# One unit of the first convolution between the third and the fourth graph product

## Chip, core and metric

The kernel runs on one core of a Trainium2 chip. The metric is device time in microseconds (us), the median of several runs. A core has five engines that run side by side and wait for each other by semaphores: TensorE (PE, matrix products, with its weight loads as PEld), VectorE (DVE), ScalarE (ACT), GpSimd (POOL) and SyncE (SP, which issues the transfers here). Sixteen DMA engines carry out the transfers and also bring the engines their instructions.

## What is computed

A block of a graph network on x of shape (48, 256, 128, 17): 48 samples, 256 channels, 128 time steps, 17 joints. Cut to what matters:

```python
xm = x.mean(axis=2)
def subset(Ai, c1w, c1b, c2w, c2b, c3w, c3b, rw, rb):      # three of them
    inp = conv1x1(rw, rb, x)                                # the first convolution
    m = tanh((c1w @ xm + c1b)[:, :, :, None] - (c2w @ xm + c2b)[:, :, None, :])
    Af = (c3w @ m + c3b) * alpha[0] + Ai                    # a 17 x 17 graph for each channel
    return einsum('ncuv,nctv->nctu', Af, inp)               # the graph product
y = relu(gbn_s * sum_of_subsets + gbn_b + x)
outs = [two branches: 1x1 convolution, relu, 5 taps over time (dilation 1, 2)]
outs += [1x1 convolution, relu, max over 3 time steps], [1x1 convolution]
return relu(concatenate(outs) + x)
```

## The kernel before

**Stages.** Three samples are in work at a time, in three stages. The first convolution of sample n + 1 (s1, into ps_inp, two banks in turn) is cut into 36 units: 6 chunks of 3 joints by 6 blocks of 128 output channels. A unit is 6 matmuls of 128x384 (high and low parts of x and of the weights: lines 780, 781, 782). ScalarE or VectorE takes each unit out (take_s1), and SyncE writes it to a scratch in HBM (write_inp).

The graph product of sample n comes in 8 pieces e = 0 to 7 (s2, line 838). SyncE reads a piece back from the scratch, with channels in another order, into one of three places of inpT (read_inp, line 339, 1.0 MB). A piece is 32 matmuls in the program, of 52 rows by 17 columns, for 16 channels in each half of the channels. They are fp32 and stand as 64 in the trace. Even pieces go into the banks ps_tr, odd ones into ps_c. ScalarE and VectorE copy the banks into yT (take_s2, lines 479 and 671).

The tail of sample n - 1 turns y back, splits it into high and low parts, and runs the later convolutions: s3 into ps_h and ps_m (6 matmuls of 128x272 each), conv into ps_c (9 matmuls).

**Order.** Nothing is scheduled by a tool. A step is one pass over 36 slots q = 0 to 35, and tables at the top of the file say in which slot each piece of work stands on each engine: S2_AT the slots of the eight graph products on PE, S2_OUT those of the copies, READ_AT those of the reads. The tail's tables run on to slot 61, and slot s of them is slot s - 36 of the step. Within a slot PE does its unit of s1 first, then topologies, the graph product, the projections, and then the tail's s3 and conv. The slots have no meaning in time beyond this order: each engine runs through its own list and waits only for semaphores.

The list is a loop over three samples in one body (the buffers go round by three), with two steps written out ahead of it and some behind it, so that a place in the body comes back every third sample.

**Names.** tr_taken and odd_taken count the copies of even and odd pieces and let PE write the banks again; tr_full and odd_full tell that a piece is through, and read_inp waits for them, because the read for e goes where e - 3 was. s1_taken lets PE write a bank of ps_inp again. odd_before and convs_before count the entries of the tables that a wait of ps_c has to allow for; odd_before looks at the odd pieces alone.

Of the kernel before, what the change touches and what calls it, by code (L numbers as in the profile page):

```python
# [63 lines left out]

TOP_AT = (0, 2, 2, 5, 9)
TOP_OUT = (1, 2, 2, 5, 9)
S2_AT = (11, 12, 15, 15, 21, 21, 24, 27)
S2_OUT = (12, 12, 16, 16, 21, 22, 27, 27)
PROJ_AT = 27
TANH_AT = 28  # L70
# [28 lines left out]
def at(slots, q):  # L99

    return [i for i, s in enumerate(slots) if s == q]
# [23 lines left out]
def build(nc, x, rw, c12, c3, atop, ind, w3, w2, rows_in, vecs_in, out):  # L125
# [5 lines left out]
    with ctx:  # L131
# [134 lines left out]
        def odd_before(q):  # L266

            return sum(s <= q for s in S2_AT[1::2])

# [508 lines left out]
        def _(pe):  # L778
# [29 lines left out]
            def topologies(n, j):  # L808
                if j == 0:
                    pe.wait_ge(tanh_ready, n + 1)  # L810
                if some(n * TRB + tr_top(j)):
                    pe.wait_ge(tr_taken[j % 2], n * TRB + tr_top(j))
                for uu in range(min(UPG, V - j * UPG)):
                    u = j * UPG + uu
                    for c in range(2):
                        ins = nc.tensor.matmul(ps_tr[j % 2][HB * c:HB * c + KC, uu * P:(uu + 1) * P],  # L816
                                               mbd[:, u * KC:(u + 1) * KC], c3T[:, c * P:(c + 1) * P],
                                               start=True, stop=True)
                ins.then_inc(tr_full[j % 2], 1)

            def s2(n, h, r, e, q):
                count, slot = eighth(h, r, e)
                banks, full = (ps_c, odd_full) if e % 2 else (ps_tr, tr_full)
                for cb in range(CB):
                    if e % 2 == 0:

                        pe.wait_ge(tr_taken[cb], n * TRB + TR_S2 + e // 2)
                        continue
                    if some(n * (NE // 2) + e // 2):
                        pe.wait_ge(odd_taken[cb], n * (NE // 2) + e // 2)  # L830
                    if some((n - 1) * NW + convs_before(q, cb)):
                        pe.wait_ge(conv_added[cb], (n - 1) * NW + convs_before(q, cb))
                pe.wait_ge(inpT_loaded[slot], count * 16 + 16)
                pe.sem_inc(graph_begun, 1)
                for i in range(4):
                    for g in range(4):
                        for cb in range(CB):
                            ins = nc.tensor.matmul(banks[cb][QW * g:QW * g + V, i * T:(i + 1) * T],  # L838
                                                   top[HB * cb:HB * cb + KC, :, QW * g + 4 * e + i],
                                                   inpT[HB * cb:HB * cb + KC, slot, 4 * g + i, :],  # L840
                                                   start=True, stop=True)
                            if i == 3 and g == 3:
                                ins.then_inc(full[cb], 1)
# [30 lines left out]
            def step(n, h, r, head, tail, ahead, more):  # L874
                for q in range(NU):
                    if ahead:
                        s1(n + 1, q)
                    for j in at(TOP_AT, q) if head else ():
                        topologies(n, j)
                    for e in at(S2_AT, q) if head else ():  # L880
                        s2(n, h, r, e, q)
# [79 lines left out]
```

## Time and profile before

| | us |
|---|---|
| median of 3 runs | 3755.7 |
| lowest and highest | 3753.86, 3760.28 |
| profiled execution, whole | 3775.28 |
| profiled execution, span | 3773.5 |
| PE busy in it | 3576.0 |
| VectorE, ScalarE, GpSimd busy | 2777.7, 2539.8, 1325.1 |

The profile is of one execution of its own, and its times are from the start of its span. A row of a timeline gives the start, the length, the engine, the line, what is written and read, the shape and how many instructions are merged, and in brackets how long the engine was idle before and what ended it. "issue" stands where no semaphore in the profile explains the idle time. Matmuls overlap, so the step from one start to the next is what one costs, and not its length.

### The profile page before, as it was taken

To read this page: it belongs to the slowest core of one execution; us is meant where nothing else is said; L and a number is where in the kernel's file an instruction comes from. 1 tells how busy PE (TensorE), PEld (TensorE's weight loads), DVE (VectorE), ACT (ScalarE), POOL (GpSimd) and SP (SyncE) were. 2 spreads that over 40 slices of the span, in tenths; PEclk is the share of its full clock that TensorE was granted. 3 is DMA by queue.
4 is the path that set the end of the run, shared out by engine and by line. 5 is a ranking of instruction groups with operands and counts; after the bars stand their busy time and mean duration, and the time that the engine had idled before them with its cause. 6 is when DMAs were issued, how large, how long until landed. Compare 5 with 4: busy or idle time off the path is not lost.

```text
span 3773.5 us, 113936 instructions
## 1 busy us (share of the span) xinstructions
PE 3576.0 (95%) x45792; PEld 3301.4 (87%) x45792; DVE 2777.7 (74%) x4591; ACT 2539.8 (67%) x4705; POOL 1325.1 (35%) x1012
## 2 busy tenths in 40 slices
PE   5999999999999999999999999999999999999996
PEld 5899888888898889989898988988989898898985
DVE  3677776777777777777777777777678777777777
ACT  3666666666766766776666766766667667676664
POOL 2343333333343333433343334333333343333430
PEclk9999999999999999999999999999999999999998
DMA  7887888777887878878887888878878888788873
GB/s 246 255 266 242 252 269 253 251 238 245 274 267 246 251 246 277 265 239 263 267 267 229 266 273 259 250 245 273 266 246 255 251 284 255 245 259 267 267 228 104
DMA packets 928622, 952.65 MB, mean 252 GB/s; under 512 B 20294, under 2 KB 657195, under 8 KB 928048
## 3 DMA queue, kind: packets, MB, share of 16 engines
q1 hardware_dynamic: 928048, 944.72, 79.9%
q8 instruction: 394, 6.46, 0.6%
q14 instruction: 180, 1.47, 0.1%
HBM read 511.71 MB, written 432.93 MB: 250 GB/s over the span
## 4 chain that ended last, share of the span: by engine, by line
PE 83%; DVE 8%; issue 5%; DMA 1%; ACT 1%; SPq 1%; POOL 0%; DVEq 0%; ACTq 0%; POOLq 0%
PE ps_inp L780 15%; PE ps_inp L782 13%; PE ps_inp L781 13%; PE ps_tr L838 5%; PE ps_c L838 5%; PE ps_tr L816 4%; PE ps_c L780 4%; PE ps_c L782 4%; PE ps_c L781 4%; PE ps_h L780 3%; PE ps_m L780 3%; PE ps_m L782 2%; PE ps_m L781 2%; PE ps_h L782 2%; PE ps_h L781 2%
## 5 line engine op out<-in xcount | busy, mean ns | idle before, releaser
L780 PE MATMUL ps_inp<-x_high,rw_high 128*128 128x384 f32 (+1 forms) x3456 | 1181.9, 342 | 67.8 <-POOL x_low L405 33.3
L461 ACT ACTIVATE inp<-ps_inp,derived 128x384 f32<-128x384 f32 (+1 forms) x1152 | 643.6, 565 | 779.5 <-PE ps_inp L782 772.6
L782 PE MATMUL ps_inp<-x_high,rw_low 128*128 128x384 f32 (+1 forms) x3456 | 1139.4, 330 | 0.0
L781 PE MATMUL ps_inp<-x_low,rw_high 128*128 128x384 f32 (+1 forms) x3456 | 1138.9, 330 | 0.0
L405 POOL TENSOR_TENSOR x_low<-x,x_high 128x768 fp32r<-128x768 f32 (+1 forms) x288 | 626.2, 2174 | 821.4 <-ACT x_high L452 821.2
L423 POOL TENSOR_TENSOR h_low<-h,h_high 128x272 fp32r<-128x272 f32 x384 | 258.0, 672 | 1602.8 <-DVE h_high L704 1602.8
L780 PEld LDWEIGHTS ps_inp<-x_high,rw_high 128*128 128x128 f32 x3456 | 655.8, 190 | 147.1 <-issue 113.0
L781 PEld LDWEIGHTS ps_inp<-x_low,rw_high 128*128 128x128 f32 x3456 | 657.9, 190 | 0.0
L782 PEld LDWEIGHTS ps_inp<-x_high,rw_low 128*128 128x128 f32 x3456 | 656.0, 190 | 0.0
L509 ACT ACTIVATE h<-ps_h,derived 64x136 f32<-64x136 f32 x1536 | 566.5, 369 | 111.3 <-PE ps_h L782 95.9
L654 DVE TENSOR_SCALAR inp<-ps_inp,derived 128x384 f32<-128x384 f32 (+1 forms) x576 | 335.9, 583 | 353.5 <-PE ps_inp L782 341.4
L739 DVE TENSOR_TENSOR x<-ps_c,x 64x374 f32<-64x374 f32 (+1 forms) x576 | 307.3, 533 | 302.2 <-PE ps_c L782 293.8
L685 DVE STREAM_TRANSPOSE z<-yT 128x512 f32<-128x512 f32 x768 | 497.1, 684 | 1.8 <-DVE yT L671 0.2
L452 ACT ACTIVATE x_high<-x 128x768 fp32r<-128x768 f32 (+1 forms) x288 | 436.1, 1514 | 69.2 <-issue 21.6
L418 POOL TENSOR_TENSOR x_sum<-x_sum,x 128x544 f32<-128x544 f32 x288 | 392.7, 1364 | 11.6
L697 DVE SCALAR_TENSOR_TENSOR y_low<-z,y_high 128x544 fp32r<-128x544 f32 x384 | 307.7, 821 | 0.8 <-ACT y_high L497 0.7
L692 DVE TENSOR_TENSOR z<-z,x 128x544 f32<-128x544 f32 x384 | 303.3, 810 | 4.9
L780 PE MATMUL ps_c<-h_high,w_high 128*128 128x374 f32 (+1 forms) x864 | 293.2, 339 | 7.9 <-POOL h_low L423 7.1
L782 PE MATMUL ps_c<-h_high,w_low 128*128 128x374 f32 (+1 forms) x864 | 288.0, 333 | 5.4 <-issue 5.2
L781 PE MATMUL ps_c<-h_low,w_high 128*128 128x374 f32 (+1 forms) x864 | 287.6, 333 | 0.0
L780 PE MATMUL ps_h<-y_high,w_high 128*128 128x272 f32 x768 | 236.8, 308 | 46.3 <-ACT h L509 24.3
L838 PE MATMUL ps_c<-inpT,top 52*17 52x128 f32 x12288 | 234.2, 276 | 49.0 <-issue 42.6
(66 smaller groups left out, 5855.5 us busy)
## 6 DMA issues: line engine op xcount, KB each, us to landing
inpT<-inp_by_row SPq DMA_DIRECT2D x384, 1024.0 KB, 9.0
inp_by_row<-inp SPq DMA_DIRECT2D x480, 576.0 KB, 5.5
x<-in_x SPq DMA_DIRECT2D x96, 748.0 KB, 9.0
out<-x SPq DMA_DIRECT2D x96, 748.0 KB, 4.0
inp_by_row<-inp SPq DMA_DIRECT2D x96, 384.0 KB, 3.5
x<-in_x SPq DMA_DIRECT2D x48, 680.0 KB, 4.8
out<-x SPq DMA_DIRECT2D x48, 680.0 KB, 3.8
inp_by_row<-yT SPq DMA_DIRECT2D x6, 832.0 KB, 8.4
```

The costliest lines, as they stand in the source:

```text
L405: nc.gpsimd.tensor_tensor(chunk(xl[k % 2], k), by_joint(r, k), chunk(xh[k % 2], k).bitcast(F32), ALU.subtract).then_inc(xl_ready, 1)
L418: nc.gpsimd.tensor_tensor(acc[:, :, :], first, xb[r][:, :, (i + 1) * ACC:(i + 2) * ACC], ALU.add).then_inc(acc_step, 1)
L452: nc.scalar.activation(chunk(xh[k % 2], k), by_joint(r, k), ACT.Copy).then_inc(xh_ready, 1)
L461: nc.scalar.activation(staged(k, b), ps_s[q % 2][:, 0:vs * T].rearrange("c (v t) -> c v t", t=T), ACT.Identity, bias=der[:, D_IN + b:D_IN ...
L509: ins = nc.scalar.activation(in_rows(hf[k % 2][e * CH:(e + 1) * CH, br, :], br), steps_of(ps_h[rows, 0:YW], br, e), ACT.Relu, bias=der[row ...
L654: nc.vector.tensor_scalar(staged(k, b), ps_s[q % 2][:, 0:vs * T].rearrange("c (v t) -> c v t", t=T), der[:, D_IN + b:D_IN + b + 1], None, ...
L685: ins = nc.vector.transpose(z[k % 2][:, cb, :, :], yT[:, cb, k * TS:(k + 1) * TS, :])
L697: nc.vector.scalar_tensor_tensor(yl[k % 2][:, :, :].rearrange("c b (t u) -> c (b t) u", u=V), z[k % 2][:, :, :, 0:V].rearrange("c b t u -> ...
L780: nc.tensor.matmul(out, w[0], a[0], start=first, stop=False)
L781: nc.tensor.matmul(out, w[0], a[1], start=False, stop=False)
L782: return nc.tensor.matmul(out, w[1], a[0], start=False, stop=last)
L838: ins = nc.tensor.matmul(banks[cb][QW * g:QW * g + V, i * T:(i + 1) * T], top[HB * cb:HB * cb + KC, :, QW * g + 4 * e + i], inpT[HB * cb:H ...
```

## The change

One number of S2_AT goes from 15 to 14: the third product, e = 2, stands behind the unit of slot 14.

```diff
 TOP_AT = (0, 2, 2, 5, 9)
 TOP_OUT = (1, 2, 2, 5, 9)
-S2_AT = (11, 12, 15, 15, 21, 21, 24, 27)
+S2_AT = (11, 12, 14, 15, 21, 21, 24, 27)
 S2_OUT = (12, 12, 16, 16, 21, 22, 27, 27)
```

PE alone gets another order. Its list in slots 14 and 15, before. The rows of lines 780 to 782 between the first and the last of a group are left out; ps_h is the tail's s3, ps_inp the unit.

```order
L782 MATMUL ps_inp<-x_high,rw_low 128x384
L780 MATMUL ps_h<-y_high,w_high 128x272 [waits hf_ready,y_split]
...
L780 MATMUL ps_inp<-x_high,rw_high 128x384 [waits s1_taken1]
...
L838 MATMUL ps_tr<-inpT,top 17x128 [waits inpT_loaded1,tr_taken0,tr_taken1]
L838 MATMUL ps_tr<-inpT,top 17x128 x31
L838 MATMUL ps_c<-inpT,top 17x128 [waits conv_added1,inpT_loaded2,odd_taken1,odd_taken0,conv_added0]
L838 MATMUL ps_c<-inpT,top 17x128 x31
L780 MATMUL ps_m<-y_high,w_high 128x272 [waits p_added,mf_ready]
```

The same place of the changed kernel:

```order
L782 MATMUL ps_inp<-x_high,rw_low 128x384
L838 MATMUL ps_tr<-inpT,top 17x128 [waits inpT_loaded1,tr_taken0,tr_taken1]
L838 MATMUL ps_tr<-inpT,top 17x128 x31
L780 MATMUL ps_h<-y_high,w_high 128x272 [waits hf_ready,y_split]
...
L780 MATMUL ps_inp<-x_high,rw_high 128x384 [waits s1_taken1]
...
L838 MATMUL ps_c<-inpT,top 17x128 [waits conv_added1,inpT_loaded2,odd_taken1,odd_taken0,conv_added0]
L838 MATMUL ps_c<-inpT,top 17x128 x31
L780 MATMUL ps_m<-y_high,w_high 128x272 [waits p_added,mf_ready]
```

The product e = 2 (ps_tr) moves ahead of the tail's ps_h of slot 14 (6 matmuls) and of the unit of slot 15 (6 matmuls). These twelve stand between the products now, and each wait moves with its matmul. Where there is no tail yet, the unit alone stands there.

SyncE's list is the same in both kernels. Around slot 15, with the read for e = 5 (the row that waits for tr_full1, which product e = 2 sets) and the read for e = 6 (odd_full1, set by e = 3):

```order
L321 DMA inp_by_row<-inp 128x9x128 [waits s1_taken1,s1_taken0]
L339 DMA inpT<-inp_by_row 128x4x512 [waits tr_full1]
L339 DMA inpT<-inp_by_row 128x4x512 [waits odd_full1]
L321 DMA inp_by_row<-inp 128x9x128 [waits s1_taken1,s1_taken0]
L345 DMA out<-x 128x2x748 [waits outB_done,outA_done]
```

Nothing moved in it; what its reads wait for comes at another time.

## Rows read from the trace of the kernel before

**Rows 1.** Page, busy time by engine, and the chain that ended last.

```profile
PE 3576.0 (95%) x45792; PEld 3301.4 (87%) x45792; DVE 2777.7 (74%) x4591; ACT 2539.8 (67%) x4705; POOL 1325.1 (35%) x1012
...
PE 83%; DVE 8%; issue 5%; DMA 1%; ACT 1%; SPq 1%; POOL 0%; DVEq 0%; ACTq 0%; POOLq 0%
```

**Rows 2.** Waits of PE: who for whom, us in total, times, longest us.

```profile
PE ps_c L838 <- issue: 42.6, 25, 3.6
...
PE ps_c L838 <- DMA inpT<-inp_by_row: 3.7, 1, 3.7
PE ps_c L838 <- DVE x L739: 2.2, 3, 1.1
```

**Rows 3.** Timeline of PE, five stops inside the fourth product.

```profile
329.77 1.22 PE L838 MATMUL ps_c<-inpT,top 52*17 52x128 f32 x33 [2.33 <-issue]
...
409.86 0.42 PE L838 MATMUL ps_c<-inpT,top 52*17 52x128 f32 x7 [1.20 <-issue]
...
486.95 1.10 PE L838 MATMUL ps_c<-inpT,top 52*17 52x128 f32 x58 [0.78 <-issue]
...
2639.24 0.70 PE L838 MATMUL ps_c<-inpT,top 52*17 52x128 f32 x33 [2.33 <-issue]
...
3400.78 0.42 PE L838 MATMUL ps_c<-inpT,top 52*17 52x128 f32 x7 [1.45 <-issue]
```

**Rows 4.** Page, DMA queue, kind: packets, MB, share of 16 engines.

```profile
q8 instruction: 394, 6.46, 0.6%
```

**Rows 5.** The same view, window 1567.0 to 1567.1 us.

```profile
q8 instruction: 1, 0.02, 65.8%
```

**Rows 6.** Timeline of PE, slots 14 and 15 of sample 19.

```profile
1563.91 0.34 PE L782 MATMUL ps_inp<-x_high,rw_low 128*128 128x384 f32 x1
...
1565.19 0.34 PE L782 MATMUL ps_inp<-x_high,rw_low 128*128 128x384 f32 x1
...
1565.71 0.34 PE L782 MATMUL ps_inp<-x_high,rw_low 128*128 128x384 f32 x1
1565.98 1.16 PE L838 MATMUL ps_tr<-inpT,top 52*17 52x128 f32 x64
...
1569.38 0.42 PE L838 MATMUL ps_c<-inpT,top 52*17 52x128 f32 x7 [1.21 <-issue]
```

**Rows 7.** Timeline of PE, slot 15 of sample 20, without a stop.

```profile
1644.19 0.34 PE L782 MATMUL ps_inp<-x_high,rw_low 128*128 128x384 f32 x1
1644.46 1.16 PE L838 MATMUL ps_tr<-inpT,top 52*17 52x128 f32 x64
1645.55 1.15 PE L838 MATMUL ps_c<-inpT,top 52*17 52x128 f32 x64
...
1646.86 0.29 PE L781 MATMUL ps_m<-y_low,w_high 128*128 128x272 f32 x1
```

**Rows 8.** Timeline of PE, around product e = 0 in slot 11.

```profile
1553.64 0.34 PE L782 MATMUL ps_inp<-x_high,rw_low 128*128 128x384 f32 x1
...
1555.23 0.29 PE L781 MATMUL ps_h<-y_low,w_high 128*128 128x272 f32 x1
```

**Rows 9.** DMA queues, window 2317.0 to 2317.5 us.

```profile
q8 instruction: 1, 0.02, 13.8%
```

**Rows 10.** Timeline of PE, product e = 0 of sample 29.

```profile
2317.87 1.16 PE L838 MATMUL ps_tr<-inpT,top 52*17 52x128 f32 x64
```

**Rows 11.** Timeline of ScalarE, units 15 and 16 of sample 20.

```profile
1645.12 0.56 ACT L461 ACTIVATE inp<-ps_inp,derived 128x384 f32<-128x384 f32 x1
...
1648.74 0.58 ACT L461 ACTIVATE inp<-ps_inp,derived 128x384 f32<-128x384 f32 x1 [0.71 <-PE ps_inp L782]
```

**Rows 12.** Timeline of SyncE, window 1567 to 1568 us.

```profile
1567.21 0.53 SPq L339 DMA_DIRECT2D inpT<-inp_by_row  x1
```

**Rows 13.** DMA packets, window 1559 to 1567 us.

```profile
DMA packets 1408, 2.72 MB, mean 340 GB/s; under 512 B 49, under 2 KB 249, under 8 KB 1408
```

## The prediction

> **What bounds the kernel now.** I read the page first: TensorE (PE) is busy for 95% of the span, and the chain of work that ended last is PE for 83% [rows 1]. So a microsecond counts if PE executes or waits for it. Next the waits of PE, sorted by total: its longest single cause is "issue" in front of the graph product's matmuls into ps_c, 42.6 us in 25 idle times, a wait that no semaphore explains [rows 2]. The timeline says where. In slot 15 the third product (ps_tr) and the fourth (ps_c) stand back to back, and in 22 samples PE stops inside the fourth, always in front of its 32nd, 58th or 7th matmul. (Samples count from 0 to 47.) Which one it is goes with the place of the sample in the loop of three: samples 3, 6, 9... (kind A) stop after 31 matmuls, 7 of them, 13.6 us in all; samples 4, 7, 10... (kind B) after 57, all 14, 23.3 us; kind C once after 6, 0.8 us. [rows 3] has the first and the last of A and of B, and the one of C; together 37.7 us, and 37.7 of the 42.6 us are these (the other three idle times come to 4.9 us).
>
> A fixed place in the program, and no semaphore: PE has run out of instructions. The queue named "instruction" moved 394 packets and 6.46 MB, so 16 KB in one [rows 4]. I count the program: a row of 128x384 or 128x272 is two instructions (a weight load and a matmul), a row of L838 is four (64 matmuls traced for 32 rows). From A's place to B's place is 2048, which is 8 times 256, and every place where PE stops is one of the same grid of 256. So a packet holds 256 instructions, and PE stops where a new packet begins and has not come. In sample 19 (B) the packet moves within 1567.0 to 1567.1 us [rows 5], and PE goes on at 1569.38 [rows 6].
>
> **What the change adds.** It moves 128 instructions (product e = 2) ahead of 24 others, ps_h of slot 14 and the unit of slot 15. No instruction is added or removed. What it adds is one more turn from wide matmuls to the product and back. A clean pair, sample 20, from the start of the last matmul before it to that of the second one behind it: 1644.19 to 1646.86, 2.67 us [rows 7]. A normal step of that kind would be 0.17 + 0.13 = 0.30, so the pair costs 2.37. A product alone, slot 11, with the same neighbours as e = 2 will have: 1553.64 to 1555.23, 1.59 us [rows 8], less 0.30 is 1.29. Two alone are 2.58, so the change adds 0.21 us a sample. 48 samples: 10.1 us, if nothing hides it.
>
> **What hides it.** Where PE stops anyway for a packet that comes at its own time, 0.21 us more work in front of the stop only shortens the stop. That is so in 7 + 14 + 1 samples. In sample 0 the fourth product waits 3.7 us for its data [rows 2], and in the last one for VectorE, which hide it too. 24 samples remain: 24 x 0.21 = **5.0 us**. Without that cover it is 10.1; the least is 0.
>
> **Does a packet come earlier?** This decides the sign. In A the packet's grid place before the stop lies in front of unit 14, in C two slots earlier: the change reorders instructions between two grid places, their sum is the same, and so is the time from the one to the other. In B the earlier grid place is touched: before, it lies 4 instructions into the unit of slot 15, after, 15 into product e = 2. PE reaches it 1565.19 - 1563.91 = 1.28 us behind the last matmul of unit 14 now [rows 6], and would after 0.27 (the step into a product, 1565.98 behind 1565.71) + 7 x 0.017 (a product's pace, 64 matmuls from 1644.46 to 1645.55) = 0.39. If fetching starts when PE executes that place, B gains 0.89 us 14 times, 12.5 us. But fetching is ahead of execution: in sample 29, slot 11, the grid place is 17 matmuls into the product that starts at 2317.87, and its packet moved before 2317.5 [rows 9, 10]. The request is thus made at least 38 instructions ahead of execution (34 in the product, and the two matmuls with their loads that 0.4 us hold). In B the place lies 30 behind the start of unit 14 (12 of the unit, 2 waits, 12 of ps_h, 4), so there it is made before unit 14 starts, in front of everything that moves. So I take 0 for this gain, by [rows 9, 10], and keep 12.5 as the other end.
>
> The sentence of the Trainium skill that bears on this is in "Runtime: NRT & Kernel Launch", section "Instruction fetch mechanics": the sequencer fetches the next 16 KiB page while it executes the current one, and the crossing is mostly hidden. Here 37.7 us are not hidden, so the row decides. By the page's rule nothing would shrink to cover the new turns, and the sum would be 10.1 us, 3766.
>
> **What else moves.** ScalarE, VectorE, GpSimd and SyncE keep their order of instructions, but three of them get their input at other times. ScalarE: unit 15 and ps_h come about 1.3 us later. It takes unit 15 at 1645.12 now, about 0.6 us after PE is through with it, then works on and idles 0.71 us for unit 16 [rows 11]. After, it starts some 0.8 us later and the pause is used up; unit 16 comes 0.2 later too. Nothing on the path; if that cover is short by 0.1 us, unit 18 is the next to want that bank, two units on. VectorE waits for e = 2 and for e = 3 in turn and does as before. SyncE: the read for e = 5 waits only for product e = 2, so it goes out about 1.8 us earlier (1567.21 now [rows 12]; e = 2 starts at 1563.91 + 0.27 = 1564.18 in place of 1565.98), 1.0 MB. Queued behind it: the x load or the read for e = 6, which wait for later things anyway. The DMA engines move 340 GB/s there without a lull [rows 13], so this fills no gap, and what it can do to the instruction packets is the rival on the slow side.
>
> **Forecast: 3755.7 + 5.0 = 3760.7, said as 3761.** The sum is made against the profiled execution, span 3773.5 us and 3775.3 with what lies around it; that is 19.6 us above the median of the runs, so it may stop more often than they do. With fewer stops there is less cover: at most 10.1 us. Main range 3756 to 3766. Chance 0.55.
>
> **Rival 1, the stops go.** If 24 other instructions (1.8 us of work) between the products give the packet time, all 37.7 us leave and nothing covers the turns: 3755.7 - 37.7 + 10.1 = 3728. For it: each of the 22 stops is in the second of a pair, and the mean, 1.7 us, is about what is put between. Against: the 1.8 us came in front of the pair before, inside the same 256 instructions. It needs a request that is made behind the grid place, at e = 2. Chance 0.10.
>
> **Rival 2, only B gains.** The request is made when PE executes the grid place: 3755.7 - 12.5 + 5.0 = 3748.2. For it: B's packet in sample 19 moves right when e = 2 ends. Against: [rows 9, 10]. Chance 0.13.
>
> **Rival 3, slower: the packet gets behind the read for e = 5.** That read was issued at 1567.21, just after the packet moved (1567.0 to 1567.1); 1.8 us earlier it is ahead. 1.0 MB at 340 GB/s is 3.1 us; a packet with half of that in front comes 1.5 us later, and in A and B 21 stops would be longer by as much: 31.5 us on top of the forecast, 3792; with a quarter in front 3776. It decides only where the packet is not yet in an engine's list at 1565.4. Against: the read for e = 4 is still moving then, so the engines have a list either way, and by [rows 9, 10] the packet was asked for before. Chance 0.15.
>
> **Rival 4, the change does not do what it says.** The order of instructions shows the unit between the products in every sample, so its chance is under 0.01. The remaining 0.07 is for shifts I can't name, such as kind A's stops, which come in 7 of 15 samples: three more or fewer are 6 us.
>
> **How the numbers follow.** A measurement here can tell about 0.2%, 7.5 us. Below 3748.2 lie rival 1, most of rival 2 and a little of the rest: 0.22. Above 3763.2 lie rival 3 and the part of the forecast with less cover: 0.31. The rest, 0.47, is within. The range leaves out rival 1 whole and the part of rival 3 with more than a quarter of the read in front: 3740 to 3780.
>
> **What would show it.** In slot 15: the step from unit 14 to e = 2 of 0.27 us, ps_h 1.1 us behind it, unit 15 between the products. PE's issue waits in front of ps_c go from 42.6 us to 42.6 - 22 x 0.21, about 38; kind B stops again after 57 matmuls, by 1.0 to 2.1 us. If that row falls under 25 us, rivals 1 or 2 are right; if it is over 55, rival 3 is. ScalarE's pause before unit 16 goes from 0.7 to about 0. The forecast is wrong if the product alone costs less than 0.1 or more than 0.3 us over its share of a pair, or if the request for instructions depends on what stands in the last 20 instructions before the place.

## The result, and the profile after

| | before | changed |
|---|---|---|
| median, us | 3753.7 (6 runs) | 3717.7 (6 runs) |
| profiled execution, us | 3775.3 | 3710.9 |
| its span | 3773.5 | 3709.1 |

The ratio is 0.9905, with a 95% interval of 0.9883 to 0.9926: 36 us faster, where 5 us slower was forecast. It is below the range (3740 to 3780) and near rival 1, which had a chance of 0.10.

The page of the changed kernel, busy time by engine and the chain that ended last (before: [rows 1]):

```profile
PE 3556.3 (96%) x45792; PEld 3276.6 (88%) x45792; DVE 2769.4 (75%) x4591; ACT 2540.9 (69%) x4705; POOL 1328.5 (36%) x1012
...
PE 84%; DVE 7%; issue 4%; DMA 1%; ACT 1%; SPq 1%; POOL 0%; DVEq 0%; ACTq 0%; POOLq 0%
```

The waits of PE after (who for whom, us in total, times, longest us; before: [rows 2]):

```profile
PE ps_inp L780 <- issue: 27.6, 13, 2.7
...
PE ps_c L838 <- issue: 5.1, 6, 3.4
...
PE ps_c L838 <- DMA inpT<-inp_by_row: 2.5, 1, 2.5
```

The issue wait in front of the graph product falls from 42.6 to 5.1 us, where 38 was forecast: the stops are gone. The span is 64.4 us shorter. 37.5 of them are that row, 19.7 are PE's busy time (3576.0 to 3556.3), and the last 7 are spread over smaller waits. The two profiled executions differ by more than the medians do, so these shares say where the time came from, and the 36 us say how much it is.

Slot 15 of sample 19 after, the place of [rows 6]:

```profile
1527.42 0.34 PE L782 MATMUL ps_inp<-x_high,rw_low 128*128 128x384 f32 x1
1527.69 1.16 PE L838 MATMUL ps_tr<-inpT,top 52*17 52x128 f32 x64
1528.78 0.39 PE L780 MATMUL ps_h<-y_high,w_high 128*128 128x272 f32 x1
1529.01 0.29 PE L781 MATMUL ps_h<-y_low,w_high 128*128 128x272 f32 x1
...
1530.50 0.34 PE L782 MATMUL ps_inp<-x_high,rw_low 128*128 128x384 f32 x1
1530.77 1.16 PE L838 MATMUL ps_c<-inpT,top 52*17 52x128 f32 x64
1531.86 0.39 PE L780 MATMUL ps_m<-y_high,w_high 128*128 128x272 f32 x1
1532.09 0.29 PE L781 MATMUL ps_m<-y_low,w_high 128*128 128x272 f32 x1
```

The fourth product runs its 64 matmuls in one piece. Each product alone takes 1.59 us from the last wide matmul before it to the second behind it (1527.42 to 1529.01, 1530.50 to 1532.09), as in slot 11 [rows 8].

**The busy time.** The prediction counted a stop at its own length. The timeline of the kernel before shows what follows one, here the first of [rows 3]. The same unit of work runs at two paces:

```profile
332.44 0.52 PE L780 MATMUL ps_inp<-x_high,rw_high 128*128 128x384 f32 x1
332.76 0.52 PE L781 MATMUL ps_inp<-x_low,rw_high 128*128 128x384 f32 x1
...
337.14 0.34 PE L782 MATMUL ps_inp<-x_high,rw_low 128*128 128x384 f32 x1
337.31 0.34 PE L780 MATMUL ps_inp<-x_high,rw_high 128*128 128x384 f32 x1
```

A step costs 0.32 us first, and 0.17 later. The stretches of the same window (start and end, length, then busy us and count of PE, PEld, DVE, ACT, POOL, then PE's granted clock, DMA share, GB/s):

```profile
326.00:329.00 3.00, 1.44 (x87) 0.93 (x65) 0.77 (x2) 2.94 (x7) 2.93 (x2) 1.00 1.07 360
329.80:331.00 1.20, 1.20 (x34) 0.79 (x33) 0.00 (x0) 0.00 (x0) 1.20 (x2) 0.50 0.99 315
331.00:333.00 2.00, 2.00 (x8) 2.00 (x9) 1.01 (x2) 0.00 (x0) 0.50 (x1) 0.50 0.87 270
333.00:335.00 2.00, 2.00 (x8) 2.00 (x8) 0.13 (x1) 0.40 (x1) 0.00 (x0) 0.50 0.95 290
335.00:337.00 2.00, 2.00 (x10) 2.00 (x10) 0.02 (x1) 1.52 (x4) 0.00 (x0) 0.67 0.55 213
337.00:339.00 2.00, 2.00 (x13) 2.00 (x12) 1.08 (x2) 0.97 (x2) 0.00 (x0) 1.00 0.01 4
```

PE stood still for 2.33 us and came back at 0.50, that is 1.2 GHz, for some 6.5 us (329.8 to about 336.3). Half of that, some 3 us, is lost on top of the 2.33. The mean granted clock of the whole run says the same:

```profile
core 0: 3773.5 us, clock 0.985
```

and of the changed kernel:

```profile
core 0: 3709.1 us, clock 0.991
```

A share of 0.015 of 3773.5 is 57 us lost to the lower level, 0.009 of 3709.1 is 33: 23 us less (the third decimal is worth 2 us either way). Not every stop is followed by the lower level: 9 of the 22 are, for 37.5 us in all, in which 18.8 us are lost. A stop of 1.45 us was among the nine, one of 2.61 us was not.

With the turns added (below, 10 us) PE's busy time should fall by 13, and fell by 19.7. The 6 or 7 us between are what a stop costs beside its idle time. In sample 19 the second matmul behind the pair is

```profile
1569.95 0.29 PE L781 MATMUL ps_m<-y_low,w_high 128*128 128x272 f32 x1
```

From 1565.71 [rows 6] that is 4.24 us, where the clean pair of [rows 7] took 2.67. It is 1.57 more, and the bracket shows 1.21 of it as idle time. The other stops at full clock cost 0.30 to 0.38 us beside theirs too, and 22 times 0.3 is 6.6 us.

### The profile page after: what moved, and what is told of

Read it like the earlier page. It is cut to its first block, busy times and chain, and to the rows that moved or that the text cites. A ratio compares the mean times of both kernels' runs of the same rounds, so it can differ in the third digit from the quotient of the medians.

```text
span 3709.1 us, 113936 instructions
## 1 busy us (share of the span) xinstructions
PE 3556.3 (96%) x45792; PEld 3276.6 (88%) x45792; DVE 2769.4 (75%) x4591; ACT 2540.9 (69%) x4705; POOL 1328.5 (36%) x1012
## 4 chain that ended last, share of the span: by engine, by line
PE 84%; DVE 7%; issue 4%; DMA 1%; ACT 1%; SPq 1%; POOL 0%; DVEq 0%; ACTq 0%; POOLq 0%
PE ps_inp L780 15%; PE ps_inp L782 14%; PE ps_inp L781 14%; PE ps_tr L838 5%; PE ps_c L838 4%; PE ps_tr L816 4%; PE ps_c L780 4%; PE ps_c L782 4%; PE ps_c L781 4%; PE ps_h L780 3%; PE ps_m L780 3%; PE ps_h L782 2%; PE ps_h L781 2%; PE ps_m L782 2%; PE ps_m L781 2%
## 5 line engine op out<-in xcount | busy, mean ns | idle before, releaser
L697 DVE SCALAR_TENSOR_TENSOR y_low<-z,y_high 128x544 fp32r<-128x544 f32 x384 | 298.7, 798 | 0.8 <-ACT y_high L497 0.7
L497 ACT ACTIVATE y_high<-z 128x544 fp32r<-128x544 f32 x384 | 247.3, 665 | 30.6 <-DVE z L692 27.4
```

## The experiments

All ratios are to the kernel before, run beside them. "Place" is where a packet of 256 instructions ends and the next begins.

### Which side of the pair moves, and the read for e = 5

**x1**, the fourth product later instead of the third earlier:

```diff
-S2_AT = (11, 12, 15, 15, 21, 21, 24, 27)
+S2_AT = (11, 12, 15, 16, 21, 21, 24, 27)
```

> The third product stays where it was, the fourth goes behind the unit of slot 16: the pair is broken from its other side. Two units and the tail's work of slot 15 stand between the two products. Theory S (separation): PE stopped because two products stood back to back, and the packet for a place in the second one comes only when the first is through. Then the stops in the fourth go here as well: the issue waits in front of ps_c fall from 42.6 to under 8 us, PE's busy time falls by some 20 us, and the median is 3718, within 8, as in the changed kernel. Theory R (the read for e = 5, which the change brings forward by 1.8 us, is what helps): the read is not brought forward here, so the stops stay, and the median is 3750 to 3766. Theory G (luck of the grid of 256 instructions): no instruction in front of the fourth product moves but by 24 to 30 places, the place in kind B is the 22nd of 32 rows in place of the 28th: it gives no reason for fewer stops, so 3750 to 3766 again.

Measured 3762.1 us, ratio 1.0001 (0.9983 to 1.002). PE's waits:

```profile
PE ps_c L780 <- DVE yT L671: 39.2, 47, 0.9
...
PE ps_c L838 <- issue: 6.9, 9, 2.4
```

The stops went, 42.6 to 6.9 us, with the third product and the read where they were. So the time missed the forecast of theory S and the row met it: a new wait took the gain. The convolution of slot 16 writes ps_c and now waits for VectorE to copy the fourth product out, 47 times by 0.8 us. The fourth product starts 4.4 us behind the third here, 1.1 before, so PE comes to the place in it some 3 us later, while the packet comes when it did. To part the pair on this side costs what it brings.

**x2**, both in slot 14, as a pair:

```diff
-S2_AT = (11, 12, 15, 15, 21, 21, 24, 27)
+S2_AT = (11, 12, 14, 14, 21, 21, 24, 27)
```

> Both products stand in slot 14: the third is as early as in the changed kernel, and the pair stays a pair. The grid of 256 now falls in kind A on row 23 of the fourth product, in C on row 10 of it, in B on row 4 of the third (of 32 each). Theory S with the place: stops stay in kind A (late in the second product, as B's were, so nearly all of 15, about 1.5 us each) and come in some of C; those of B go, since a place in the first product of a pair has its packet. So about 20 to 25 us of stops, issue waits before ps_c 20 to 32 us, median 3725 to 3745. Theory R (the earlier read, or the earlier third product, is enough): no stops, 3710 to 3725. Theory that any pair stops in every kind: 40 us of stops, 3750 to 3765.

Measured 3794.1 us, ratio 1.0078 (1.0062 to 1.0095), some 50 us above what theory S had.

```profile
PE ps_c L838 <- DVE x L739: 61.0, 47, 1.5
...
PE ps_c L838 <- issue: 6.6, 5, 3.3
```

Here the fourth product waits 1.3 us for VectorE before it starts, 61 us that the forecast did not have. That wait parts the pair as instructions would: 3 stops of kind A are left inside the fourth product in the loop (2.9 us), and one of kind C (0.4). Mean clock 0.992: waits of 1.3 us, 47 of them, cost no clock.

**x3**, the changed kernel with the read for e = 5 held back:

```diff
-            def read_inp(n, h, r, e):
+            def read_inp(n, h, r, e, ahead=True):
...
+                if e == 5 and ahead:
+                    sp.wait_ge(s1_full[1], (n + 1) * (NU // 2) + 8)
...
```

> The changed kernel, with SyncE's read for e = 5 held back until PE is through with unit 15, so that it goes out about 1.3 us later than in the changed kernel, near where it went out before. Theory S: the read has no part in it; no stops in the fourth product, the median is that of the changed kernel, 3718 within 6. Theory R: the earlier read is what keeps the packets in time (or the DMA engines less filled at the place); then the stops come back, at least 20 of the 37 us, and the median is 3740 or more. If the later read is late for product e = 5 in slot 21, that shows as a wait of PE for inpT, and up to 1 us a sample, 3718 to 3766, is then that wait and not the stops.

Measured 3728.7 us, ratio 0.9903 (0.9886 to 0.992), the changed kernel's 0.9905. In sample 19 the read goes out 3.2 us behind the start of the third product instead of 1.2. So the earlier read has no part in the gain that could be told from noise; 1.9 us of stops are left in the fourth product, where the changed kernel has 1.1.

### Where the grid of 256 falls

Idle instructions on PE ahead of the loop move every place in it, and nothing else:

```diff
+            for _ in range(128):
+                pe.sem_inc(graph_begun, 1)
             pe.wait_ge(setup_done, 1)
```

> The kernel before, with 128 instructions that do nothing (an increment of a semaphore that nobody waits for) on PE ahead of the loop, so that the grid of 256 falls 128 instructions earlier in the loop. In slot 15 the places now fall in the third product in kinds A and C (rows 17 and 4) and B (row 29); in slot 21, the other pair, they fall on row 7 (C) and 19 (A) of the sixth product, and in B on its very end. Theory S with the place: the stops of slot 15 go, since places in the first of a pair have their packets, and stops come in slot 21 in A (half of 15, as A's before, about 1.9 us each) and a few in C: 10 to 20 us in place of 37.7, and a median of 3715 to 3735. Theory P (a stop belongs to slot 15, because of the DMA traffic or the waits there, wherever the grid falls): the stops stay in slot 15, now in the third product, and the median stays at 3750 to 3760. 128 instructions more cost under 3 us once.

x4 measured 3807.3 us, ratio 1.0101 (1.0078 to 1.0124). The stops left slot 15 and came to the other pair, in slot 21, as theory S with the place had it, but in kind B, at the pair's last row, 14 times in the loop. The one of sample 19:

```profile
1583.27 0.40 PE L838 MATMUL ps_c<-inpT,top 52*17 52x128 f32 x1 [2.59 <-issue]
```

and its waits in all:

```profile
PE ps_inp L780 <- issue: 55.4, 27, 4.2
PE ps_c L838 <- issue: 37.8, 15, 3.1
```

The stop at the start of the loop grew too, from 29.3 to 45.3 us, and 10 us came right behind slot 15's pair in kind C. Those I had not expected, and the time missed by 70.

> The changed kernel with the grid of 256 moved by 128 idle instructions ahead of the loop (as x4 for the kernel before). Theory L (length between places): crossing a place asks for the next packet; it moves 1 to 3 us later and PE can use it about 1.4 us behind that, so PE stops wherever its work from one place to the next is shorter than about 4 us, whatever stands there. By it the change is worth only what it lengthens. Here the pair in slot 21 lies between two places in kind B, 1.9 us of work, and is untouched: its 15 stops of 2.3 to 3.4 us stay, 38 us. In slot 15, kind C, the change stretches the shortest piece from 2.4 to 4.7 us, so that the 14 stops of 0.8 to 1.1 us in front of the second unit behind the pair go, about 13 us, with 0 to 10 us of clock. So 3807 less 13 to 23, 3784 to 3794, and slower than the kernel before. Theory S (the pair in slot 15 is the bad place, and parting it gains what it gained): 3807 less 36, 3771.

y1, the changed kernel plus 128: 3811.1 us, ratio 1.0137 (1.0101 to 1.0172). No stop stood in the fourth product, and the change brought nothing. The forecast of theory L, 13 to 23 us less than x4, missed: of C's stops, 10.1 us in x4, 6.3 stay.

> The kernel before, with 224 idle instructions ahead of the loop; both pairs stay pairs. The shortest pieces between places become 3.2 us (kind B, place at row 14 before the end of the pair in slot 15 or just behind it) and 3.5 us (kind A, row 24 of the fourth product); all others are 4.6 us or more. In the kernel before they are 2.5, 4.1 and 4.4. Theory L: stops of 0 to 1.5 us in A and B, 10 to 25 us in all in place of 37.7, and hardly any longer than 1.5 us, so less time at the low clock: 3730 to 3750, faster than before with nothing changed but the place. Theory S: the fourth product stops in A and B as before, with the place in it in kind A still and for B behind it: 3750 to 3766.

y2 measured 3790.2 us, ratio 1.0075 (1.0046 to 1.0104), issue waits before ps_c:

```profile
PE ps_c L838 <- issue: 43.5, 26, 3.6
```

Theory L missed: A stopped 14 times in the fourth product, 25.5 us, and C 5 times, 8.6 us.

> The changed kernel with 224 idle instructions: shortest pieces 3.65 us (kind A, slot 15) and then 5.0 us and more; in the changed kernel itself they are 3.8, 4.2 and 4.4. Theory L: about as many stops as the changed kernel or a few less, 3705 to 3722, so within 0.3% of it. Theory S: no pair in slot 15, no stops, the same 3718 within 6, so this run only tells L from a third view, that any shift of the grid costs (x4's 42 us): 3745 or more.

y4, the changed kernel plus 224: 3752.9 us, ratio 0.9988 (0.9966 to 1.0009).

```profile
PE ps_c L838 <- issue: 8.0, 13, 2.1
```

A's place has as much work in front of it as in y2, about 3.6 us from the place before, and yet 25.5 us of stops became 0.4. So the length between places alone does not decide, which sinks theory L as I had it. The packets of A tell why: counted from the last matmul of unit 14, they start at 3.4 us in y2 and at 1.5 us in y4 (medians of the loop's samples). What brings them forward stands under "What holds the request back". Both +224 kernels are some 35 us above their twins at 0, 24 us of it as waits of PE in front of ps_h (69.7 in y2, 46.1 before). Why these grow is open.

> The kernel before, 64 idle instructions ahead of the loop. Places: slot 15, row 13 (B) and row 0 (A) of the fourth product, row 20 of the third (C); slot 21, row 23 of the sixth product (C), fifth product (A, B). Theory S with the place: stops in B (the place before lies 74 instructions ahead of the third product, as it did 62 ahead in A of the kernel before: about half of them, 2 us each, 15 us), few in A, and all 14 in C of slot 21, 1.8 to 2.5 us each, 25 to 35 us. Sum 40 to 50 us, median 3755 to 3785. Theory L (length between places alone): B of slot 15 has more than 6.5 us and doesn't stop, nor does C of slot 21 with 4.6 us; the shortest is 3.05 us behind slot 21's pair in A, 14 stops of 1 us or more: 15 us in all, 3735.

> The changed kernel with the same 64. Theory S with the place: what the change is worth is what stops in the fourth product, here those of B of slot 15, and those of slot 21 stay: z3 less 15 to 25 us (stops and the clock behind them). If the change were worth 36 us wherever the grid falls, z3 less 36; by theory L nothing, the same as z3.

z3 measured 3733.6 us, ratio 0.9927 (0.9898 to 0.9956); z4 3721.7, 0.9905 (0.9888 to 0.9921). In z3 B stops 11 times in the fourth product, 14.2 us (8 of the stops make up 13.7 of them), about as theory S had it; C's stops in slot 21 did not come, and the ones that theory L had behind slot 21's pair did (18.1 us, 14 times, and 16.8 in z4). Both were right in part.

The four positions side by side, in us; the stops are those of the loop:

| idle instructions | stops in the fourth product, before | changed | median, before | changed |
|---|---|---|---|---|
| 0 | 37.7 | 1.1 | 3753.7 | 3717.7 |
| 64 | 14.8 | 1.2 | 3733.6 | 3721.7 |
| 128 | 0 | 0 | 3807.3 | 3811.1 |
| 224 | 34.1 | 2.1 | 3790.2 | 3752.9 |

By the medians the change is worth 36, 12, -4 and 37 us. By the ratios, each to the kernel before run beside it, it is 36, 8, -14 and 33. It brings about what stood still inside the fourth product, and nothing where nothing did. (At 64 and 128 the intervals of the two kernels overlap; at 64 the changed kernel has 4.9 us of stops in the third product that the other has not.) The grid alone is worth more than the change: the kernel before spans 3733.6 to 3807.3.

### Half of the parting, and parting where nothing stops

**z1**: the third product behind ps_h of slot 14, so that the unit of slot 15 alone is between:

```diff
                     for e in at(S2_AT, q) if head else ():
-                        s2(n, h, r, e, q)
+                        if e != 2:
+                            s2(n, h, r, e, q)
...
+                    if head and q == S2_AT[2]:
+                        s2(n, h, r, 2, q)
```

> The third product stands behind ps_h of slot 14 instead of ahead of it, so only the unit of slot 15 (6 matmuls, about 0.9 us with its turn 1.1) is between the products, half of what the change puts there. The places fall as in the changed kernel, in B on row 28 and in A on row 16 of the fourth product. Theory S: in slot 15 PE has its packet about 2.7 us behind the end of the third product (1.0 to the place and a stop of 1.7 in B of the kernel before); 1.1 us more work leaves stops of about 0.6 in B (8 us) and up to 0.9 in A (3 to 6 us); none is as long as 1.5 us, so the half-clock stretches behind them go. Issue waits before ps_c 15 to 25 us, median 3722 to 3735. If a stop were a matter of yes or no, of standing back to back, the stops are gone whole: 3718. If it needs both groups between: 3745 or more.

Measured 3750.7 us, ratio 0.9985 (0.9967 to 1.0003).

```profile
PE ps_c L838 <- issue: 26.2, 21, 3.4
```

B stops 14 times by 1.2 us (1.7 before), A 6 times by 1.1. The stops shrink and don't vanish: it is not enough that the two products no longer stand back to back. The unit that is between them now stood in front of both before, so what PE does from the earlier place of B to the later one has grown by one turn alone, 0.2 us. And the packet does not come forward as in the changed kernel. The packets of B start 3.25 us behind the last matmul of unit 14 on average, 3.50 in the kernel before and 1.74 in the changed one. The turn and the 0.25 us together are the 0.5 us by which the stops shrank. The gain was smaller than I had it.

**z2**: the changed kernel with slot 21's pair parted as well, S2_AT = (11, 12, 14, 15, 20, 21, 24, 27).

> The changed kernel with the pair of slot 21 parted too, by one unit, no shift of the grid. In the kernel before and in the changed one that pair shows no stop, since its places lie in the fifth product or in front of it. So nothing is to be won, and what is added is one more turn: the run measures the price that the prediction gave a turn, 0.21 us times 48 = 10 us. Theory S: changed kernel plus 0 to 10 us, 3718 to 3728. If parting a pair gained by itself (without a place in its second product), below 3710.

Measured 3722.7 us, ratio 0.9909 (0.9892 to 0.9925), PE busy:

```profile
PE 3566.9 (96%) x45792; PEld 3273.4 (88%) x45792; DVE 2785.5 (75%) x4591; ACT 2543.9 (68%) x4705; POOL 1331.3 (36%) x1012
```

Busy time is 10.6 us above the changed kernel's 3556.3 at the same mean clock of 0.991: 48 x 0.22. The price of a turn, 0.21, was right.

**y3**: the same with 128 idle instructions, where slot 21 does stop.

> The kernel of y1 with the pair of slot 21 parted too (the fifth product one slot earlier). Theory L: the piece of 1.9 us in kind B becomes about 3.7 us, so the 15 stops of 2.3 to 3.4 us (38 us) shrink to 0 to 1 us each, and the half-clock stretches that follow them go: y1 less 35 to 55 us, 3730 to 3755. A stop that is the fetching's own and doesn't depend on the work between the places would stay: y1's time. If the parting itself costs (one more turn, 0.21 us), 10 us more.

Measured 3780.8 us, ratio 1.0069 (1.0045 to 1.0093), 30 us below y1. The 14 stops shrink from 32.2 to 22.6 us; I had expected them nearly gone.

### What makes the packet late

w1 to w3 were to take data off the DMA engines, and did not. Each cut stood behind a condition of this form:

```diff
+                if not isinstance(n, int):
+                    dst, src = dst[:, 0:1], src[:, 0:1]
```

SyncE's list is written out for every sample, so n is always a number there and the condition never holds. The cuts never took effect: nothing is left out, and the traffic is as before.

> The kernel before, but in the loop each read into inpT brings only the first quarter of its piece (256 KB in place of 1.0 MB); the graph product then uses old data for the rest, so the output is not the block's. The DMA engines move some 40% fewer bytes. Theory D (the packet stands behind data on the DMA engines): kind A's and B's stops shrink from 37.7 to under 15 us, the packets come within 1 to 2 us of the place before, and the median falls by 30 us or more. Theory E (the packet's time is set by TensorE's own progress, whatever the DMA engines carry): B stops 14 times by 1.5 to 2 us as before, 20 us or more, and the median stays within 10 us of 3757.

> As w1, and in the loop the writes to the scratch bring one joint of three, the loads of x and the stores of the output 8 of 44 steps: the DMA engines are free most of the time; the output is again not the block's. Theory D: no stop in the fourth product longer than 0.5 us, and those at the loop's start (29 us) shrink too; median 3700 or less. Theory E: kind B still stops 14 times, 15 us or more.

> The changed kernel with the data traffic cut as in w2, wrong output as there. Theory D: both have no stops, so w3 is above w2, by the price of a turn, 0 to 10 us. Theory E: w3 is 15 to 30 us below w2, as the change takes the stops away.

```profile
DMA packets 928622, 952.65 MB, mean 253 GB/s; under 512 B 20294, under 2 KB 657195, under 8 KB 928048
```

This is w2's row. The three are repeats of the two kernels, and worth as much: 3756.0 and 3761.2 us for the one before (ratios 1.0011 and 0.9992), 3724.8 for the changed one (0.9914, 0.9864 to 0.9965), with issue waits before ps_c of 28.7, 40.4 and 6.0 us. So with the 42.6 of [rows 2] this row of the kernel before varies by 14 us from one execution to the next.

v1 (the kernel before) and v2 (the changed one) have the condition right:

```diff
+                if n >= 4:
+                    vs = 1
...
+                if n >= 4:
+                    dst, src = dst[:, 0:1], src[:, 0:1]
...
-                cols = cols_of(WIN[w])
+                cols = cols_of((WIN[w][0], WIN[w][1] if n < 4 else 8))
```

> The kernel before, but from the fifth sample on SyncE reads a quarter of each piece (256 KB in place of 1.0 MB), writes one joint of each chunk to the scratch, and loads and stores 8 of 44 time steps; the output is not the block's. PE's work is the same. Theory D (the packet stands behind data on the DMA engines): no stop in the fourth product longer than 0.5 us, packets within 1.5 us of the place before, the stops at the loop's start (29 us) shrink too, median 3700 or less. Theory E (TensorE's own progress sets the time): kind B still stops 14 times, 15 us or more, median 3740 or more.

> The changed kernel with the data traffic cut as in v1, output not the block's. Theory D: neither has stops, so v2 is above v1 by the price of a turn, 0 to 10 us. Theory E: v2 is 15 to 36 us below v1, as the change takes the stops away whatever the DMA engines carry.

v1's traffic:

```profile
DMA packets 421743, 326.19 MB, mean 88 GB/s; under 512 B 20295, under 2 KB 353068, under 8 KB 421169
```

Its slot 15 of sample 19:

```profile
1531.90 0.34 PE L786 MATMUL ps_inp<-x_high,rw_low 128*128 128x384 f32 x1
...
1533.97 1.16 PE L842 MATMUL ps_tr<-inpT,top 52*17 52x128 f32 x64
1535.12 1.15 PE L842 MATMUL ps_c<-inpT,top 52*17 52x128 f32 x64
```

v1 measured 3715.2 us, ratio 0.9895 (0.9866 to 0.9924). No stop is left in the fourth product in the loop, with the pair still a pair, and the stop at the loop's start falls from 29.3 to 15.2 us. The stops need the data on the DMA engines. Theory E is out. (The median is above the 3700 I named: PE now waits 82 us in front of ps_h, for ScalarE and VectorE, in place of 46.) v2 measured 3724.4 us, ratio 0.9919 (0.9896 to 0.9943): with no stop to take away, the change is 9.2 us slower. That is its turns, for which the prediction had 10.1, though the two intervals overlap.

When the packet comes, in sample 19. The window in which it starts, of the changed kernel (1529.0 to 1529.1 us):

```profile
q8 instruction: 1, 0.02, 63.9%
```

of v1 (1532.4 to 1532.5):

```profile
q8 instruction: 1, 0.02, 60.0%
```

and of v2 (1537.6 to 1537.7):

```profile
q8 instruction: 1, 0.02, 82.8%
```

whose last matmul of unit 14 is

```profile
1538.70 0.34 PE L786 MATMUL ps_inp<-x_high,rw_low 128*128 128x384 f32 x1
```

Measured from that last matmul of unit 14, the packet starts at:

| | full traffic | little traffic |
|---|---|---|
| pair | +3.1 ([rows 5, 6]) | +0.5 (v1) |
| parted | +1.6 | -1.1 (v2) |

The other 13 samples of kind B say the same: the medians of the 14 are 3.3, 0.6, 1.7 and -1.1, in the order before, v1, changed, v2. Two effects, nearly independent. The data traffic delays the packet by 2.7 to 2.8 us in either order. The change brings the packet forward by 1.6 to 1.7 us under either traffic, so it brings the request forward.

**What holds the request back.** PE's sequencer, which hands the instructions to the engine, runs ahead of the matmuls, and stands still at a semaphore wait that is not met. The wait for hf_ready (line 849) stands in front of ps_h, and ScalarE meets it with the last of four copies out of ps_h. In sample 19 of the kernel before:

```profile
1561.02 1.52 ACT L509 ACTIVATE h<-ps_h,derived 64x136 f32<-64x136 f32 x4 [0.90 <-PE ps_h L782]
```

```profile
L849 PEldq EVENT_SEMAPHORE  x1: 51/51/51, 1562.6 to 1562.6; - x1
```

The sequencer had come to this wait from the one ahead of it (line 847) 1.4 us earlier:

```profile
L847 PEldq ALU_OP  x1: 32/32/32, 1561.2 to 1561.2; - x1
```

The copies end at 1562.54, and it passes line 849 right behind. Then it comes to line 834, the last instruction ahead of the matmuls of the third product:

```profile
L834 PEldq EVENT_SEMAPHORE  x1: 51/51/51, 1563.3 to 1563.3; - x1
```

In the changed kernel the third product stands ahead of that wait. Its line 834 in sample 19:

```profile
L834 PEldq EVENT_SEMAPHORE  x1: 51/51/51, 1524.9 to 1524.9; - x1
```

Counted from the last matmul of unit 14 (1563.91 and 1527.42), that is 0.6 us ahead before and 2.5 ahead after. It is so in all 42 samples of the loop, and under little traffic too. The packets of B follow the place of the third product against that wait: where it stands ahead (the changed kernel, x2, x3, z2) the medians are 1.7, 1.8, 1.6 and 1.6 us, where it stands behind (the kernel before, x1, z1) 3.3, 3.3 and 3.2. No run moves or takes away the wait alone. So the order in time is shown, and that the wait is what holds the request back is the reading that fits all seven.

**A version that beats both** did not come out of this. The changed kernel has the lowest median of all that compute the block; z4 and z2 stand 4 and 5 us above it, which their intervals don't tell from it.

## Why the prediction was wrong

- **What bounds the kernel, and what the stops are.** Right. PE bounds it, and at four positions of the grid the stops stood at a multiple of 256 and moved with it (x4, y2, z3).
- **The cost of a turn**, 0.21 us a sample. Right: 10.6 us of busy time in z2, 9.2 us between v1 and v2. That the stops would hide it in 22 samples fell with the stops.
- **"Does a packet come earlier?"** This step failed. It took 0 for the gain, because a packet in sample 29 moved before its product began [rows 9, 10], and put the request for kind B "before unit 14 starts, in front of everything that moves". The request does not stay put: the packet of v2 starts 1.1 us ahead of the last matmul of unit 14 and that of v1 0.5 behind it, with next to no data in its way. [rows 9, 10] showed that fetching runs ahead of execution. They did not show by a constant number of instructions: PE's sequencer is ahead until a semaphore holds it, here hf_ready, and the prediction looked at waits of PE's matmuls alone. The other end that the step kept, 12.5 us for B, was too small as well. It counted 0.89 us by which PE passes the place earlier, and the packet came 1.6 us earlier. With that off, of stops that last 1.7 us on average, and 0.2 us more work ahead of the place, nothing is left.
- **The stops cost their own length.** Missed. Nine of them also left PE at 1.2 GHz for the next microseconds, which made 37.7 us of stops worth some 19 more, and each cost 0.3 us beside its idle time. With rival 1's sum, -37.7 + 10.1 = -27.6, the 23 us of clock and the 6.6 beside the idle times, that is -57; the profiled execution shows -64, and the other 7 are spread over smaller waits.
- **Rival 1.** Its number came near, and the condition that it named, a request made behind the place, is what kind A below points to. Its reason, that 24 instructions between the products give the packet time, does not: in B they lengthen the work ahead of the place by 0.2 us, and the packet comes 1.6 us earlier.
- **Rival 3**, the read for e = 5 ahead of the packet. Its mechanism (data delays the packet) is real, 2.7 us by v1. Its place is not: the read went out 1.8 us earlier in the changed kernel as said, and x3, with it late again, is the same.
- **Kind A.** Its stops, 13.6 us, went too, though nothing moved across its earlier place. Under little traffic (v1) they are gone as well; under full traffic its packets come 2.0 to 6.7 us behind that place before, and 2.8 to 4.5 after. x1, where the third product stays, keeps the late ones (up to 6.8). A's earlier place lies in front of the wait for hf_ready, and yet under little traffic its packets come 1.2 us earlier with the change (medians -0.3 in v1 and -1.5 in v2, from the last matmul of unit 14), though four of v1's 14 are as early as v2's. So the request seems to be made some way behind the place, where the wait can still hold it. How far behind is not settled. Nor is why only 7 of A's 14 samples stop, and under full traffic A's packets are spread too widely to tell how much the change moves them.
- **ScalarE.** As forecast, nothing of it on the path. It takes unit 15 0.8 us later against unit 14, and the 0.71 us of [rows 11] stand before unit 15 now, with none before unit 16:

```profile
1607.89 0.58 ACT L461 ACTIVATE inp<-ps_inp,derived 128x384 f32<-128x384 f32 x1 [0.69 <-PE ps_inp L782]
...
1610.91 0.58 ACT L461 ACTIVATE inp<-ps_inp,derived 128x384 f32<-128x384 f32 x1
```

The profiled execution of the kernel before was 19.6 us above its median, as the prediction noted; part of that is the number of stops: w2's profiled execution, with 40.4 us of these waits, took 8 us more than w1's with 28.7 (3761.2 and 3753.3).

## What to carry to other kernels

An idle time that no semaphore explains and that comes back at a fixed place was a packet of instructions come late in this kernel: count the instructions, and see whether the places lie on one grid. What helps there is to keep a wait that is met late out of the way of the sequencer ahead of a run of short instructions, less data on the DMA engines at that moment, or another place, which a few idle instructions ahead of a loop try out; a change's worth holds only for the place at which it was measured. Price a stop of PE at its idle time, 0.3 us beside it, and the clock behind it where the trace shows one. Take a request's lead from the place itself, with the waits of the sequencer, and not from another place.

## What the runs showed of the hardware

- The packet of 16 KB waits for data: 326 MB in place of 953 brought it 2.7 us sooner and took all stops in the fourth product away, though the queue of instruction packets had 0.6% of the DMA engines' time [rows 4].
- From the start of the packet until PE went on it took 2.2 to 2.7 us, in all 22 stops of the kernel before.
- The packets of kind B started 1.6 us earlier where PE's sequencer reached the third product 1.9 us earlier, ahead of a semaphore wait.
- 128 idle instructions ahead of a loop cost 1% (x4), 64 gained 0.7% (z3).
- The branch back to the loop's start costs 2.3 us a turn (29.3 us in 13), 3.5 with 128 idle instructions ahead, and 1.2 with little traffic. The Trainium skill, "Runtime: NRT & Kernel Launch", section "Instruction fetch mechanics", says that a taken branch to a place outside the current pages stalls until that page is fetched; these rows agree. The same section calls the crossing of a 16 KiB boundary mostly hidden: with little traffic (v1) it is, with full traffic it is not.
- Waits of 1.3 us, 47 of them, left the mean clock at 0.992 (x2); the stop of 2.33 us above was followed by 6.5 us at 1.2 GHz, and 9 of the 22 stops by some.
